# Eight-head node step with rows centred by their weights, ELU in other operations and pieces of two blocks; last node step in halves

**Profile.** How to read it: one execution, slowest core, us unless ns; L and a number is a source line. 1 busy time by engine, 2 the same in 40 slices (tenths; PEclk the granted TensorE clock), 3 DMA queues, 4 the chain that set the end, 5 groups by cost and what they waited for, 6 DMA issues and landing times. The chain is left out here.

```text
span 8343.1 us, 145495 instructions
## 1 busy us (share of the span) xinstructions
PE 6100.5 (73%) x28965; PEld 3942.5 (47%) x28966; DVE 6047.6 (72%) x16583; ACT 3863.2 (46%) x10711; POOL 5506.8 (66%) x5385
## 2 busy tenths in 40 slices
PE   3685878874777776888876888877576665677776
PEld 2343555553555544555553444433355554455554
DVE  9996767767777765777766888887556665678887
ACT  1584444434555644555533434333344543344443
POOL 0576777751777775777755766666477776577775
PEclk6897778777999988999988988888778787677775
DMA  2002555552344453444446767767355557455555
GB/s 79 1 1 52 134 134 135 135 112 77 110 117 117 117 111 94 133 118 116 120 113 177 200 188 193 190 188 179 91 144 149 147 150 125 107 149 136 141 142 105
DMA packets 719751, 1048.72 MB, mean 126 GB/s; under 512 B 303180, under 2 KB 519756, under 8 KB 718924
## 3 DMA queue, kind: packets, MB, share of 16 engines
q0 software_dynamic: 281600, 792.78, 37.4%
q1 hardware_dynamic: 437324, 247.03, 11.6%
HBM read 969.66 MB, written 69.30 MB: 125 GB/s over the span
## 5 line engine op out<-in xcount | busy, mean ns | idle before, releaser
L999 POOL DMA_INDIRECT rows<-table,slots x5088 | 5123.6, 1007 | 2309.6 <-issue 1477.9
L1112 PE MATMUL ps_sum<-rows,onehot 128*128 128x256 f32 (+3 forms) x10176 | 3644.4, 508 | 824.3 <-issue 322.0
L1112 PEld LDWEIGHTS ps_sum<-rows,onehot 128*128 128x128 f32 x10176 | 2188.9, 229 | 1769.2 <-issue 924.6
L1226 DVE TENSOR_TENSOR acc<-acc,ps_sum 128x256 f32 (+3 forms) x4208 | 1882.8, 447 | 943.7 <-PE ps_sum L1112 436.0
L1091 PE MATMUL ps_own<-sall,turned 128*128 x7776 | 588.0, 172 | 591.2 <-DVE turned L1185 584.9
L1091 PEld LDWEIGHTS ps_own<-sall,turned 128*128 128x128 bf16 x7776 | 476.8, 99 | 996.5 <-issue 891.7
L1039 ACT ACTIVATE apart<-iota_row,slots 128x128 f32<-128x128 f32 x2544 | 807.6, 388 | 6.6
L1025 ACT ACTIVATE raw<-score 128x32 f32<-128x32 f32 (+1 forms) x440 | 96.4, 219 | 1422.7 <-DVE score L1203 1419.8
L285 PE MATMUL ps_part_half<-tiles_half,lanes_half 128*128 128x440 f16 x3200 | 693.0, 361 | 23.9 <-DVE tiles_half L165 21.8
L1216 DVE TENSOR_TENSOR rows<-rows 128x256 f32<-128x256 f32 x1664 | 697.0, 419 | 5.2 <-issue 3.4
L173 ACT ACTIVATE dist_half<-iota_row,neg_lane_by_src 128x128 f32<-128x128 f32 x1600 | 510.8, 390 | 399.1 <-PE ps_part_half L285 369.3
(11 more groups left out here) (341 smaller groups left out, 5506.3 us busy)
## 6 DMA issues: line engine op xcount, KB each, us to landing
rows<-table,slots POOLq DMA_INDIRECT x5088
near<-nodes_by_src SPq DMA_DIRECT2D x440, 128.0 KB
near<-nodes_by_dst SPq DMA_DIRECT2D x416, 128.0 KB
acc<-table SPq DMA_DIRECT2D x147, 128.0 KB
slots<-slots_by_dst SPq DMA_DIRECT2D x832, 4.0 KB
table<-rows_sage_out SPq DMA_DIRECT2D x49, 260.0 KB
x<-acc SPq DMA_DIRECT2D x98, 128.0 KB
acc<-x SPq DMA_DIRECT2D x98, 128.0 KB
```

The source lines that it names most:

```text
L999: pool.indirect_dma_start(rows[:, u % R, j, :], None, T, bass.IndirectOffsetOnAxis(ap=slots[:, u % S, j, 0:1], axis=0)).then_inc(m.gathere ...
L1112: last = pe.matmul(ps_sum[(GC * u + q) % SUMS][:, 0:summed_cols], onehot[:, u % RO, G * q + j, :], rows[:, u % R, G * q + j, 0:summed_cols ...
L1226: dve.tensor_tensor(place, place, ps_sum[(GC * u + q) % SUMS][:, 0:summed_cols].rearrange("p (b w) -> p b w", b=1), ALU.add).then_inc(m.ad ...
```

**Timings so far.**

- time, median of 3: 8323.92 us (8319.52 to 8325.48)
- the profiled execution: 8345.56 us, span 8343.1 us
- TensorE matmul busy: 6100.5 us, 73% of the span
- VectorE busy: 6047.6 us, 72%
- GpSimd busy: 5506.8 us, 66%
- ScalarE busy: 3863.2 us, 46%
- mean granted TensorE clock: 0.831

**Computes.**

```python
def _gat_layer(x, src, dst, W, b, a, g, beta, N, concat):
    h = x @ W.T + b
    d = W.shape[0]
    s_src = h @ a[:d]
    s_dst = h @ a[d:]
    score = s_src[src] + s_dst[dst]
    e = jnp.exp(-jax.nn.leaky_relu(score, ALPHA))
    h_prime = jax.ops.segment_sum(e[:, None] * h[dst], src, num_segments=N)
    mu = jnp.mean(h_prime, axis=-1, keepdims=True)
    var = jnp.var(h_prime, axis=-1, keepdims=True)
    h_prime = (h_prime - mu) * jax.lax.rsqrt(var + LN_EPS) * g + beta
    return jax.nn.elu(h_prime) if concat else h_prime
...
    heads = [_gat_layer(embeds, src, dst, W_heads[i], b_heads[i], a_heads[i], g_heads[i], beta_heads[i], N, concat=True) for i in range(H)]
    x = jnp.concatenate(heads, axis=1)
    out = _gat_layer(x, src, dst, W_out, b_out, a_out, g_out, beta_out, N, concat=False)
    return jax.nn.elu(out)
...
x = _layernorm(x + _L0_gnn_ref(...))    # attention over 8 heads of 32
x = _layernorm(x + _L1_gnn_ref(...))    # two mean-aggregating layers
x = _layernorm(x + _L2_gnn_ref(...))    # the layers above: 8 heads of 64, then one of 256
x = _layernorm(x + _L3_gnn_ref(...))    # attention over 4 heads of 64 with self loops
return x
```

**Change tried.** In `SageOut.setup_dve` the weights and the bias that make the eight-head rows have each head's mean over its 64 columns taken off, once; the score columns are folded from other copies of the weights and stay as they are. As the sums are linear in the rows, the per-head mean of the sums is then zero up to rounding, and `Heads` drops its mean, its scaling and its subtraction: ScalarE squares `acc` directly, and the first scaling reads `acc`. ELU is max(z, exp(-relu(-z)) - 1): ScalarE makes the Relu and the Exp, VectorE one operation. All run in pieces of two blocks (the last of one), handed on piece by piece, TensorE too; the slots of the step move back by up to four. `Last` has its whole-batch additions and its statistics in halves, with slots further apart. The parts of the diff for `Last` are cut.

```diff
@@ -2153,6 +2153,16 @@
         v.check()
 
 
+def centre_sum(dve, mean, row):
+
+    return dve.tensor_reduce(mean, by_heads(row, 8), AX_X, ALU.add)
+
+
+def centre_apply(dve, mean, row):
+    hw = 2 * D // 8
+    return dve.scalar_tensor_tensor(by_heads(row, 8), per_row(mean, [P, 8, hw]), -1.0 / hw, by_heads(row, 8), ALU.mult, ALU.add)
+
+
 class SageOut(Sage):
 
 
@@ -2180,7 +2190,7 @@
         yield from at.to(10)
         self.weights_in(pe)
         fold(pe, m, st.ps_x, self.wr2, self.heads, 4, 2, 16).then_inc(m.step_folded, 1)
-        yield from at.to(16)
+        yield from at.to(20)
         pe.wait_ge(m.step_fold_taken, self.at["fold"] + 1)
         for c in range(4):
             last = pe.matmul(st.ps_y[:, 0:16], self.brep[:, c, :], self.heads[:, c, :], start=(c == 0), stop=(c == 3))
@@ -2190,10 +2200,18 @@
         dve, m, at, st, F = self.engine["dve"], self.m, Slots(), self.st, 2 * D
         yield from at.to(13)
         self.weights_in(dve)
+        centred = [(st["small"][:, c, :], self.w2[:, c, 0:F]) for c in range(2)] + [(st["small"][:, 2, :], self.bias2[:, 0:F])]
+        for n, (mean, row) in enumerate(centred):
+            yield from at.to(13 + n)
+            centre_sum(dve, mean, row).then_inc(m.centred, 1)
+        for n, (mean, row) in enumerate(centred):
+            yield from at.to(16 + n)
+            dve.wait_ge(m.centred, n + 1)
+            centre_apply(dve, mean, row)
         dve.wait_ge(m.step_folded, self.at["fold"] + 1)
         dve.tensor_copy(self.w2[:, :, F:F + 16], st.ps_x[:, 0:32].rearrange("p (c h) -> p c h", h=16))
         dve.tensor_copy(self.brep[:], self.bcol[:].rearrange("p (c n) -> p c n", n=1).to_broadcast([P, 4, P])).then_inc(m.step_fold_taken, 1)
-        yield from at.to(19)
+        yield from at.to(22)
         dve.wait_ge(m.step_folded, self.at["fold"] + 2)
         dve.tensor_copy(self.bias2[:, F:F + 16], st.ps_y[:, 0:16]).then_inc(m.step_fold_taken, 1)
         dve.wait_ge(m.step_fold_taken, self.at["fold"] + 2)
@@ -2282,12 +2300,13 @@
 
     marks = 0
     name = "per_head"
-    vec, act_steps, hops, hops_back, for_pe, folds, uses_scores = 8, 0, 3, 3, 1, 2, True
+    vec, act_steps, hops, hops_back, for_pe, folds, uses_scores = 10, 4, 5, 9, 4, 2, True
+    pieces = ((0, 2), (2, 4), (4, 6), (6, SB))
 
     def make(self):
         A, F = self.A, 2 * D
         for name, shape in (("z", [P, SB, F]), ("e", [P, SB, F]), ("xT", [P, 2, 4 * P]),
-                            ("mu", [P, SB * 8]), ("var", [P, SB * 8])):
+                            ("var", [P, SB * 8])):
             self.each(name, shape)
         self.w = w = self.sb("w", [P, 4, D + 2])
         self.heads = heads = self.sb("heads", [P, 2, 16])
@@ -2328,77 +2347,90 @@
     def sp(self, b):
         sp, at = self.engine["sp"], Slots()
         blks = self.blocks(sp, "sp", b)
-        yield from at.to(46)
+        yield from at.to(50)
         self.store_taken(sp, blks, self.st["rows"], self.m.T[4], 0, b)
 
     def pe(self, b):
         pe, m, at, st = self.engine["pe"], self.m, Slots(), self.st
-        yield from at.to(28)
+
+        def parts(k):
+            pe.wait_ge(m.step_pe, self.at["pe"] + self.for_pe * b + k // 2 + 1)
+            return [st["e"][:, k, c * P:(c + 1) * P] for c in range(4)]
+
+        yield from at.to(32)
         pe.wait_ge(m.step_fold_taken, self.at["fold"] + 2)
-        pe.wait_ge(m.step_pe, self.at["pe"] + b + 1)
-        yield from self.turn_and_multiply(pe, at, 28, self.p(b), lambda k: [st["e"][:, k, c * P:(c + 1) * P] for c in range(4)],
-                                          lambda k: self.chain(pe, st.ps_y, D + 2, st["xT"][:, k % 2, :], 4, self.w))
+        yield from self.turn_and_multiply(pe, at, 32, self.p(b), parts, lambda k: self.chain(pe, st.ps_y, D + 2, st["xT"][:, k % 2, :], 4, self.w))
 
     def act(self, b):
         act, at, st = self.engine["act"], Slots(), self.st
+        z, e = st["z"], st["e"]
         a = self.scalar_side(act, b)
-        yield from at.to(11)
-        a.take_over()
-        a.hand_over(act.activation(st["e"][:], st["z"][:], ACT.Square))
-        yield from at.to(16)
+        yield from at.to(6)
+        self.summed_up(act, b)
+        for n, (lo, hi) in enumerate(self.pieces):
+            yield from at.to(6 + n)
+            a.hand_over(act.activation(e[:, lo:hi, :], self.acc[:, bass.ds(b * SB + lo, hi - lo), :], ACT.Square))
+        yield from at.to(14)
         a.take_over()
         a.hand_over(act.activation(st["var"][:], st["var"][:], ACT.Sqrt))
-        yield from at.to(24)
-        a.take_over()
-        a.hand_over(act.activation(st["e"][:], st["z"][:], ACT.Exp))
-        yield from self.copy_turned(act, at, 29, self.p(b), 4)
+        below_zero = []
+        for n in range(len(self.pieces) + 1):
+            yield from at.to(26 + n)
+            if n > 0:
+                lo, hi = self.pieces[n - 1]
+                a.tock(below_zero[n - 1])
+                a.hand_over(act.activation(e[:, lo:hi, :], e[:, lo:hi, :], ACT.Exp, scale=-1.0))
+            if n < len(self.pieces):
+                lo, hi = self.pieces[n]
+                a.take_over()
+                below_zero.append(a.tick(act.activation(e[:, lo:hi, :], z[:, lo:hi, :], ACT.Relu, scale=-1.0)))
+        yield from self.copy_turned(act, at, 33, self.p(b), 4)
+        a.check()
 
     def dve(self, b):
         dve, m, at, st, F, H = self.engine["dve"], self.m, Slots(), self.st, 2 * D, 8
         HW = F // H
-        z, e, mu, var, rows, gain, bias = st["z"], st["e"], st["mu"], st["var"], st["rows"], self.gain, self.bias
+        z, e, var, rows, gain, bias = st["z"], st["e"], st["var"], st["rows"], self.gain, self.bias
         v = self.vector_side(dve, b)
         by_head = lambda t: t.rearrange("p b (h w) -> p (b h) w", h=H)
-        parts = ((0, 4), (4, SB))
-
-        def sums(lo, hi):
-            return by_head(self.acc[:, bass.ds(b * SB + lo, hi - lo), :])
-
-        def per_head(t, lo, hi):
-            return per_row(t[:, lo * H:hi * H], [P, (hi - lo) * H, HW])
-
-        def halved(first, op):
-            for n, (lo, hi) in enumerate(parts):
-                yield from at.to(first + n)
-                last = op(lo, hi)
-            return last
-
-        yield from at.to(6)
-        self.summed_up(dve, b)
-        v.settled((yield from halved(6, lambda lo, hi: dve.tensor_reduce(mu[:, lo * H:hi * H], sums(lo, hi), AX_X, ALU.add))))
-        v.settled(dve.tensor_scalar(mu[:], mu[:], 1.0 / HW, None, ALU.mult))
-        self.stored(dve, b)
-        v.hand_over((yield from halved(8, lambda lo, hi: dve.tensor_tensor(by_head(z[:, lo:hi, :]), sums(lo, hi), per_head(mu, lo, hi), ALU.subtract))))
+
+        def rows_of_gain(k, lo, hi):
+            return per_block(gain[:, k, :], [P, hi - lo, F])
+
+        for n, (lo, hi) in enumerate(self.pieces):
+            yield from at.to(9 + n)
+            v.take_over()
+            last = dve.tensor_reduce(var[:, lo * H:hi * H], by_head(e[:, lo:hi, :]), AX_X, ALU.add)
+        v.settled(last)
         yield from at.to(13)
-        v.take_over()
-        v.settled((yield from halved(13, lambda lo, hi: dve.tensor_reduce(var[:, lo * H:hi * H], by_head(e[:, lo:hi, :]), AX_X, ALU.add))))
         v.hand_over(dve.tensor_scalar(var[:], var[:], 1.0 / HW, LN_EPS, ALU.mult, ALU.add))
-        yield from at.to(18)
+        yield from at.to(16)
         v.take_over()
         v.settled(dve.reciprocal(var[:], var[:]))
-        v.settled((yield from halved(18, lambda lo, hi: dve.tensor_tensor(by_head(z[:, lo:hi, :]), by_head(z[:, lo:hi, :]), per_head(var, lo, hi), ALU.mult))))
-        v.settled((yield from halved(20, lambda lo, hi: dve.tensor_tensor(z[:, lo:hi, :], z[:, lo:hi, :], per_block(gain[:, 0, :], [P, hi - lo, F]), ALU.mult))))
-        v.hand_over((yield from halved(22, lambda lo, hi: dve.tensor_tensor(z[:, lo:hi, :], z[:, lo:hi, :], per_block(gain[:, 1, :], [P, hi - lo, F]), ALU.add))))
-        yield from at.to(26)
-        v.take_over()
-        v.settled(dve.tensor_scalar(e[:], e[:], 1.0, -1.0, ALU.min, ALU.add))
-        v.settled((yield from halved(26, lambda lo, hi: dve.tensor_tensor(e[:, lo:hi, :], e[:, lo:hi, :], z[:, lo:hi, :], ALU.max))))
-        dve.memset(st["mark"][:, 0:1], 0.0).then_inc(m.step_pe, 1)
+        self.stored(dve, b)
+        self.summed_up(dve, b)
+        scaled, gained = [], []
+        for n, (lo, hi) in enumerate(self.pieces):
+            yield from at.to(16 + n)
+            scaled.append(v.tick(dve.tensor_tensor(by_head(z[:, lo:hi, :]), by_head(self.acc[:, bass.ds(b * SB + lo, hi - lo), :]),
+                                                   per_row(var[:, lo * H:hi * H], [P, (hi - lo) * H, HW]), ALU.mult)))
+        for n, (lo, hi) in enumerate(self.pieces):
+            yield from at.to(20 + n)
+            v.tock(scaled[n])
+            gained.append(v.tick(dve.tensor_tensor(z[:, lo:hi, :], z[:, lo:hi, :], rows_of_gain(0, lo, hi), ALU.mult)))
```

(96 more changed lines are left out.)

**Effect.** The edit saved 1.5% of the run time.

The changed kernel takes 8198.97 us (median of 4 runs, 8190.73 to 8226.54) against 8324.7 us before; the ratio is 0.9853 with the interval 0.984 to 0.9866. That is 126 us by the medians, where 58 were forecast, and it lies under the stated range. The profiled execution took 8226.54 us with a span of 8224.1 us, 119 us less than the profiled execution before. Both profiled executions were slower than the medians of their kernels, by 21 us before and 28 us after.

A forecast was written before the change was run, and what follows sets the result against it. The prediction took VectorE to bound some 80 us of each eight-head batch, the gathers the rest. 42 us from the loop and about 16 us from the exposed step made 58 us less, 8266 us, 8 in 10 between 8230 and 8306.

The forecast's parts named there:

- The way: Eight-head loop: VectorE fills up where a node step runs and bounds some 80 us of each batch; the gathers the rest.
- the loop's term: Eight-head loop: VectorE passes removed from the node step give 7 us in each of six batches, 42 us.
- the 7 for 10: Eight-head loop: about 10 us less VectorE work a batch gives 7 us of time, as chain and gathers stand close behind.
- the exposed step: Seventh eight-head node step, run alone after the loop: pieces overlapping VectorE and fewer passes save about 16 us.
- the last node step: Last phase: its node step in halves is worth 0 to 10 us in its loop; none counted.
- two waits of 3.3 us: Exposed step: the reduction's wait for the Square and the minimum's for the Exp, 3.3 us each, both overlap VectorE in pieces.
- 10 us of passes: Exposed step: mean, subtraction and minimum taken out of VectorE, about 10 us.
- 3 us of the last pass: Exposed step: about 3 us of the last pass hidden behind TensorE's start.
- less 1 us: Exposed step: extra starts of the finer pieces cost 1 us.
- The feared way to the other side: Eight-head loop: ScalarE pieces ahead of the exps and finer slots cost 6 x 14 us, leaving 8350 us; slower 0.05.

**Why the forecast was too small.**

**The way was right: VectorE's node work held up the eight-head loop, and that loop gave the largest gain.** It shrank from 1403.3 to 1336.4 us. The change did two things there: VectorE's busy time in the loop fell by 53.1 us (1127.4 to 1074.3), and what is left of the node work is spread wider, with at most 2.4 us of it in one chunk where it was 4.3. Finer pieces did not matter: with the new arithmetic in halves of four and three blocks the loop took 1339.1 us. With two reductions put back on VectorE, which lengthened its busy time by 39.5 us, it took 1353.7 us.

**The first step that failed is the loop's term: 42 us, for removed work alone.** The forecast gave 7 us of time for 10 us of removed work in each of six batches, since the chain of scores and the gathers were thought to stand close behind, and it gave nothing for the wider slots. The loop lost 66.9 us, more than the 53.1 us that VectorE's busy time lost. What the term left out is shown by the old arithmetic with each half of a pass in a chunk of its own: with no pass removed, its loop took 1367.8 us, 35.4 us less, and the whole kernel was 20.5 us faster than the kernel before beside it (8294.11 and 8314.62 us, clear of the noise). Whether the 7 for 10 was wrong as well is open. With the new arithmetic in the old slots the loop took 1343.8 us, 59.4 us less for 61.5 us less of VectorE's busy time, which would be no discount at all. But that whole kernel was only 83 us faster than the kernel before; 32 of them go to the last step, as measured alone, and 13 to the exposed step (39.8 to 26.6 us in its trace), which leaves some 38 us for the loop.

A view that was at hand showed that there was something to gain behind VectorE: it was busy for 20.00 and 19.70 us of 20 in a step, with 165 and 160 GB/s of gathers, and between steps the gathers ran at 227 GB/s. GpSimd issues these gathers, and its wait for the sums fell from 187.0 us in the loop before to 146.4 us after, as the waits of the two loops show, before and then after:

```profile
ACT raw L1025 <- DVE score L1203: 804.4, 205, 8.6
...
POOL rows L999 <- PE ps_sum L1112: 187.0, 108, 11.1
...
DVE mine L1198 <- DMA rows<-table,slots: 78.4, 42, 6.5
```

```profile
ACT raw L1025 <- DVE score L1203: 722.7, 205, 8.7
...
POOL rows L999 <- PE ps_sum L1112: 146.4, 100, 11.2
...
DVE mine L1198 <- DMA rows<-table,slots: 51.1, 43, 4.4
```

**Spread work went into VectorE's own idle time.** VectorE was idle for 275.8 us of the loop before. With the old arithmetic in wider slots that fell to 234.5 us, with the two reductions put back after the change to 239.9 us; with the new arithmetic in the old slots it was 277.9 us. So in these traces the loop gets shorter by removed work, or by idle time that spread work fills. The waits of the loop with the old arithmetic in wider slots name two that shrank: GpSimd's for the sums, and VectorE's for gathered rows.

```profile
POOL rows L999 <- PE ps_sum L1112: 141.5, 96, 9.8
...
DVE mine L1198 <- DMA rows<-table,slots: 45.3, 35, 4.6
```

**How the loop's gain splits between removed work and wider slots is not shown.** By the traces removal alone gave 59.4 us, spreading alone 35.4 us, and both together 66.9 us, so that they would not add up. By the whole times the two alone come to some 38 and 20 us, and both together to about 79 us (126 less 32 for the last step and 15 for the exposed one), so that they would more than add up; the intervals of these whole times reach some 8 to 14 us to each side. Each trace is one execution, the profiled executions before and after were 21 and 28 us slower than their medians, the same eight-head step gave 1336.4 and 1324.0 us in two kernels, and the kernel before took 8344.64 us on one chip and 8314.62 us on another. Both parts are there; their shares are open. A reading that a chunk is lengthened only by what exceeds about 1.6 us of node work in it foretold 1347 us for the old arithmetic in wider slots and 1360 to 1368 us for the new one in the old slots; with loops of 1367.8 and 1343.8 us it fell.

**The second step that failed is the last node step, counted as nothing.** Its loop lost 27.7 us, and 36.4 us when the change of the last step was made alone. VectorE's work there hardly changed (895.6 us before, 891.9 us after). With the additions and the statistics over whole batches again, but in the new slots, that loop took 1087.0 us, as with halves (1085.7 us). So the wider spacing of the slots made this loop's gain, and the halves, which the change is named for, did nothing that can be seen in it. That whole kernel was 109 us faster than the kernel before beside it, where the changed one is 126 us faster, so whether the halves do something elsewhere is open. The forecast looked at the length of the operations and did not ask what spreading them over more chunks would do.

**The exposed step came out near its 16 us, in part by luck.** The forecast's own terms, two waits of 3.3 us, 10 us of passes and 3 us of the last pass, less 1 us, add up to 18.6 us and not to 16. To TensorE's first transposition the step did lose 17.6 us (38.7 to 21.1 us from the last sum). But ScalarE's first copy of a transposed piece lost only 14.9 us: it now stands in ScalarE's queue behind the Relu and Exp of all later pieces, and starts 3.8 us after the transposition where it was 1.1 us. The wait for the Square went from 3.3 to 1.2 us and the one for the exponential from 3.3 to 2.2 us; the second did not vanish because ScalarE makes a Relu and an Exp for each piece, 1040 and 1046 ns in the loop, against 1215 ns on VectorE. The whole gap lost 22.5 us. The rest of it lies ahead of the last sum and behind the copy, in stretches that took 24 to 30 us and 27 to 30 us in the traces of this case, with either step.

**The feared way to the other side did not come.** ScalarE's pieces were to hold up the loop's exponentials, and VectorE behind them, for 84 us in all. ScalarE's work in the loop rose by 23 us (566.75 to 589.46), but VectorE's wait for these exponentials was 4.0 us in the loop before and 0.3 us after, and ScalarE still waited 722.7 us for scores. The Relu brought no further table load: there are two for each batch, at the square root and at the loop's exponentials, four of each in 800 us, and 32 at the loop's line in the whole run both before and after. This agrees with the Trainium skill, page "ScalarE: Activation LUTs", section "Table sets: the hidden batching unit", which says that cheap functions such as relu are in every table set.

**One of the removed passes was cheaper than the others, as counted.** The minimum, a tensor with two constants, took 2018 ns for 3584 elements; the subtraction of two tensors took 2281 ns for 2048. The Trainium skill, page "VectorE: DVE Perf Modes", section "Mode 2×_2P — use both read ports for one tensor", says that an operation with a single tensor can read through both ports and so reach twice the rate in fp32 too; the two durations agree (0.56 and 1.11 ns an element).

**What to carry to other kernels.**

Where side work is fed into another loop's queue, ask for each chunk of that loop how much of the bounding engine's time the side work takes, as well as how much of it there is: in the last phase VectorE's work stayed at 896 and 892 us, and the loop got 28 us shorter in wider slots. Forecast the spreading as a term of its own, beside the removed work. In these traces spreading won back idle time of the bounding engine, so look at how much of that a loop has. Where a change removes work and spreads the rest, each part has to be run alone before a gain is put down to one of them, and a single trace of each is not enough to split some 70 us in 8200.

**What the runs showed of the hardware.**

Nothing of the chip itself was unexpected. The granted clock in the eight-head loop was 0.89 to 0.91 of full speed in all these kernels, and no run holds it apart from the rest.
